# The feed-forward's weights prepared inside the loop's first iterations instead of ahead of the loop

## What was changed

The four attention weights are turned and split ahead of the loop, as before. The loads of the biases, and of the first two groups' x and context, are issued before those of the feed-forward's weights. VectorE quantises the first half of gate and up at the start of iteration 2, the second half and down at the start of iteration 3, and then takes the low parts; TensorE turns these tiles, and ScalarE takes their high parts, at the start of iteration 3, in the PSUM banks of scores and values in place of the ring's. The loop is cut at another place: what was the first half of each iteration is now the second half of the one before (its stages are one less, so DEPTH is 8, and the ring's list is turned the same way). The order of each engine's instructions is otherwise kept.

```diff
-DEPTH = 9
+DEPTH = 8
+    FFN_AT = 3
 # weight_tiles(): tiles of the feed-forward's weights
+            spare = [s_bank[:, 0, :], s_bank[:, 1, :], st_bank[:], pv_bank[:]]
-                    b = ring[:, len(tiles) % 4, :]
+                    b = spare[len(tiles) % 4]
 # sync
             for i, w in enumerate((w_v, w_o)):
                 sp.dma_start(c_in[:, i], rows(w)).then_inc(w_loaded, 16)
+            # bq_t, bk_t, bv_t, bo_t, gx, gf: then_inc(b_loaded, 16)
+            sp.wait_ge(w_ps, 4)
+            for g in range(2):
+                load_x(g)
+                load_c(g)
             # the 7 loads of w_gate, w_up, w_down: then_inc(c_loaded, 16)
-            # bq_t, bk_t, bv_t, bo_t, gx, gf: then_inc(c_loaded, 16)
-            sp.wait_ge(w_ps, 4)
 # load_residual(g), and product_A(g, 0) of gpsimd, for g == 0
+                    sp.wait_ge(w_ps, TILES)
 # scalar
-            act.wait_ge(c_loaded, 16 * C_LOADS)
+            act.wait_ge(b_loaded, 16 * B_LOADS)
+            weights_high(0, ATTENTION_TILES)
...
             for it in range(ITERS):
+                if it == FFN_AT:
+                    weights_high(ATTENTION_TILES, TILES)
 # vector
-            dve.wait_ge(c_loaded, 16 * C_LOADS)
-            for i in range(2):
-                quantise(gu_in[:, i * NH:(i + 1) * NH], qh, w_quant, STEPS * i, range(STEPS))
-            quantise(down_in, qh, w_quant, 2 * STEPS, range(STEPS))
+            def quantise_weights(i):
+                if i == 0:
+                    dve.wait_ge(c_loaded, 16 * C_LOADS)
+                quantise(gu_in[:, i * NH:(i + 1) * NH] if i < 2 else down_in, qh, w_quant, STEPS * i, range(STEPS))
+            weights_low(0, ATTENTION_TILES)
+            dve.wait_ge(b_loaded, 16 * B_LOADS)
...
             for it in range(ITERS):
+                if it == FFN_AT - 1:
+                    quantise_weights(0)
+                if it == FFN_AT:
+                    quantise_weights(1)
+                    quantise_weights(2)
+                    weights_low(ATTENTION_TILES, TILES)
 # tensor
+            def weights_T(first, end):
+                for n in range(first, end):
+                    _, _, sources, needs = weight_tiles()[n]
+                    pe.wait_ge(*needs)
+                    if n >= first + 4:
+                        pe.wait_ge(w_lo, n - 3)
+                    for d, src in sources:
+                        ins = pe.transpose(d, src, ident[:])
+                    ins.then_inc(w_ps, 1)
+                pe.wait_ge(w_lo, end)
+            weights_T(0, ATTENTION_TILES)
...
             for it in range(ITERS):
+                if it == FFN_AT:
+                    weights_T(ATTENTION_TILES, TILES)
```

More of the change, by code:

```diff
@@ L135, in flamingo_block @@
         w_loaded = sem("w_loaded")
+        b_loaded = sem("b_loaded")
         c_loaded = sem("c_loaded")
@@ L220, in group @@
             return g if 0 <= g < GROUPS else None
[L223 to L232, removed]
+        RING = [(5, attn_ready, 2, 1),
                 (2, kf_ready, 4, 4),
@@ L241, in flamingo_block @@
                 (6, gu_act, 8, 2),
-                (5, x1_ready, 1, 1)]
-        GU2, XNT, GU3, CT, GU4, DN, GU5, HT0, QP, OT0, KP, OT1, XQT, HT1, HT2, VP, AT, GU0, GU1, OP = range(20)
+                (5, x1_ready, 1, 1),
+                (6, gu_read, 4, 2),
+                (1, xnT_lo, 1, 1),
+                (6, gu_read, 4, 3),
+                (1, cT_lo, 1, 1),
+                (6, gu_act, 8, 6),
+                (8, o_ready, 1, 1),
+                (6, gu_read, 4, 4),
+                (7, hqT_lo, 4, 1),
+                (1, qf_ready, 4, 4)]
+        OT0, KP, OT1, XQT, HT1, HT2, VP, AT, GU0, GU1, OP, GU2, XNT, GU3, CT, GU4, DN, GU5, HT0, QP = range(20)
         GU_USE = [GU0, GU1, GU2, GU3, GU4, GU5]
@@ L289, in weight_tiles @@
                 for k, n, rows_ in hidden_tiles(k0 // 2):
-                    b = ring[:, len(tiles) % 4, :].rearrange("p (k t) -> p k t", k=2)[0:rows_, 0:n]
+                    b = spare[len(tiles) % 4].rearrange("p (k t) -> p k t", k=2)[0:rows_, 0:n]
                     hi = wdT[0][0:rows_, k:k + n, :]
@@ L297, in weight_tiles @@
             return tiles
-        C_LOADS = 13
+        B_LOADS = 6
+        C_LOADS = 7
+        ATTENTION_TILES = 4
+        TILES = len(weight_tiles())
         block = ctx.enter_context(nc.Block())
@@ L314, in _, with load_x, load_c @@
                 sp.dma_start(c_in[:, i], rows(w)).then_inc(w_loaded, 16)
+            sp.dma_start(bq_t[:], b_q.rearrange("(m p) -> p m", p=P), allow_slow_non_contiguous=True).then_inc(b_loaded, 16)
+            sp.dma_start(bk_t[:], b_k.rearrange("(m p) -> p m", p=P), allow_slow_non_contiguous=True).then_inc(b_loaded, 16)
+            sp.dma_start(bv_t[:], b_v.rearrange("(m p) -> p m", p=P), allow_slow_non_contiguous=True).then_inc(b_loaded, 16)
+            sp.dma_start(bo_t[:], b_o.rearrange("(o d) -> o d", o=1).broadcast_to([P, D])).then_inc(b_loaded, 16)
+            sp.dma_start(gx[:], g_xattn.rearrange("(o d) -> o d", o=1).broadcast_to([P, 1])).then_inc(b_loaded, 16)
+            sp.dma_start(gf[:], g_ffn.rearrange("(o d) -> o d", o=1).broadcast_to([P, 1])).then_inc(b_loaded, 16)
+            def load_x(g):
+                wait_from(sp, xnT_ps, g - 1)
+                sp.dma_start(x_in[:, g % 2], x_g[g]).then_inc(x_loaded[g % 2], 16)
+            def load_c(g):
+                wait_from(sp, cT_ps, g - 1)
+                sp.dma_start(c_in[:, g % 2], c_g[g]).then_inc(ctx_loaded[g % 2], 16)
+            sp.wait_ge(w_ps, 4)
+            for g in range(2):
+                load_x(g)
+                load_c(g)
             gu = gu_in.rearrange("p (t d) -> p t d", d=D)
@@ L323, in _ @@
             sp.dma_start(down_in.rearrange("p (t f) -> p t f", t=KD), w_down.rearrange("(t p) f -> p t f", p=P)).then_inc(c_loaded, 16)
[L324 to L329, removed]
-            sp.wait_ge(w_ps, 4)
-            def load_x(g):
-                wait_from(sp, xnT_ps, g - 1)
-                sp.dma_start(x_in[:, g % 2], x_g[g]).then_inc(x_loaded[g % 2], 16)
-            def load_c(g):
-                wait_from(sp, cT_ps, g - 1)
-                sp.dma_start(c_in[:, g % 2], c_g[g]).then_inc(ctx_loaded[g % 2], 16)
             def load_residual(g):
@@ L343, in load_residual @@
                 wait_from(sp, stored[r], 16 * (g // X1_BUFS))
+                if g == 0:
+                    sp.wait_ge(w_ps, TILES)
                 sp.dma_start(x1[:, r], x_g[g]).then_inc(x1_loaded[r], 16)
@@ L384, in _ @@
             for it in range(ITERS):
-                if (g := group(it, 5)) is not None:
-                    load_residual(g)
-                if (g := group(it, 0)) is not None:
+                if (g := group(it, 0)) is not None and g >= 2:
                     load_x(g)
@@ L406, in _ @@
                     store(g)
+                if (g := group(it, 4)) is not None:
+                    load_residual(g)
             for r in range(X1_BUFS):
@@ L478, in product_A @@
                     wait_from(pool, hqT_ps, 3 * (g - 1))
+                if g == 0:
+                    pool.wait_ge(w_ps, TILES)
                 nc.gpsimd.tensor_tensor(h[:, g % 2, b, 0:WIDE], u[:, 0:WIDE], yh[:, 0:WIDE], ALU.mult).then_inc(h_ready, 1)
@@ L494, in _ @@
             for it in range(ITERS):
[L495 to L500, removed]
                 if (g := group(it, 7)) is not None:
@@ L526, in _ @@
                     scale_of_squares(g, squares2, var_e2, neg2, rstd2, shift2, ln2, ln2_scale, xn2_ready)
+                if (g := group(it, 3)) is not None:
+                    split_max(g, 0)
+                if (g := group(it, 5)) is not None:
+                    block_scale(qx, xq_steps, g)
+                if (g := group(it, 6)) is not None:
+                    product_A(g, 1)
         @block.scalar
         def _(act):
-            act.wait_ge(c_loaded, 16 * C_LOADS)
+            act.wait_ge(b_loaded, 16 * B_LOADS)
             nc.scalar.activation(tx[:], gx[:], ACT.Tanh).then_inc(setup_act, 1)
@@ L534, in _, with weights_high @@
             nc.scalar.activation(xnT[0][:, :, 0:P], bv_t[:].unsqueeze(2).broadcast_to([P, KD, P]), ACT.Identity).then_inc(bias_v, 1)
[L535 to L538, removed]
+            def weights_high(first, end):
+                for n in range(first, end):
+                    act.wait_ge(w_ps, n + 1)
+                    for hi, psum in weight_tiles()[n][0]:
+                        nc.scalar.activation(hi, psum, ACT.Identity).then_inc(w_hi, 1)
+            weights_high(0, ATTENTION_TILES)
             nc.scalar.activation(hqT[1][LAST:P, KF - 1, :], ident[LAST:P, 0:1].broadcast_to([LAST, TOK]), ACT.Identity, scale=0.0)\
@@ L703, in _ @@
                     exponential(g, 2)
+                if (g := group(it, 6)) is not None:
+                    up_A(g, 0)
+                if (g := group(it, 1)) is not None:
+                    normalise(x_in[:, g % 2], x_in[:, g % 2], ln1_scale, rstd, shift, g, xnT_ps, xn_ready)
```

(210 more changed lines are left out.)

## The computation

```python
def fp4_quant_dequant(x):                  # blocks of 16 along the last dim
    scale = max(max(|xb|) / 6, 1e-12)
    return _GRID[searchsorted(_MID, |xb / scale|)] * sign(xb) * scale
def fp4_linear(x, w): return einsum(fp4_quant_dequant(x), fp4_quant_dequant(w))

x = x + tanh(g_xattn) * attention(layernorm(x), ctx, ctx, W_q, b_q, W_k, b_k, W_v, b_v, W_o, b_o)
n = layernorm(x)
h = silu(fp4_linear(n, w_gate)) * fp4_linear(n, w_up)
x = x + tanh(g_ffn) * fp4_linear(h, w_down)
```

## The kernel as it stood

| what | value |
|---|---|
| time, median of 3 (lowest to highest) | 1940.56 us (1940.05 to 1940.7) |
| the profiled execution: its time, its span | 1939.32 us, 1937.5 us |
| busy share of the span: PE, DVE, ACT, POOL | 95%, 91%, 70%, 65% |
| 0 to 16 us: PE, DVE busy | 3.65, 0.00 us |
| 16 to 46 us: PE, DVE busy | 0.00, 28.92 us |
| 46 to 57 us: PE, DVE busy; granted clock | 8.20, 8.41 us; 0.66 |
| 57 to 90 us: PE, DVE busy; granted clock | 16.97, 5.64 us; 0.66 |
| 90 to 120 us: PE, DVE busy; granted clock | 20.59, 12.46 us; 0.66 |
| 120 to 148 us: PE, DVE busy; granted clock | 22.86, 14.32 us; 0.82 |
| 148 to 176 us: PE, DVE busy; granted clock | 27.13, 19.47 us; 1.00 |
| 1000 to 1100 us: PE, DVE busy; granted clock | 100.00, 95.14 us; 1.00 |
| end of GpSimd's last fill in the setup | 15.46 us |

### Its profile

The page is one execution under the profiler, slowest core; times in us unless marked ns, Lnnn a source line. Parts: engine busy times, 40 slices in busy tenths (PEclk is TensorE's granted clock), DMA queues, the critical chain, the costliest instruction groups (busy, mean ns, idle before and its releaser), DMA issues.

```text
span 1937.5 us, 50315 instructions
## 1 busy us (share of the span) xinstructions
PE 1835.5 (95%) x18232; PEld 1662.3 (86%) x18232; DVE 1757.9 (91%) x2862; ACT 1365.1 (70%) x3349; POOL 1265.9 (65%) x1741
## 2 busy tenths in 40 slices
PE   1579999999999999999999999999999999999987
PEld 1568899999999999999999999989999999999876
DVE  6347999999999999999999999999999999999987
ACT  0457777777777777777777777777777777777652
POOL 2236776767676677767676767777677767676531
PEclk6679999999999999999999999999999999999998
DMA  2476556555654655566555545655655556455300
GB/s 91 96 144 139 115 120 133 124 115 129 127 127 113 134 123 126 116 137 123 119 123 129 124 114 133 127 124 115 134 124 122 119 126 134 116 125 117 67 24 22
DMA packets 206470, 226.32 MB, mean 117 GB/s; under 512 B 27280, under 2 KB 193680, under 8 KB 193936
## 3 DMA queue, kind: packets, MB, share of 16 engines
q1 hardware_dynamic: 199696, 221.53, 52.0%
q10 hardware_dynamic: 6528, 1.57, 0.4%
HBM read 154.34 MB, written 67.11 MB: 114 GB/s over the span
## 4 chain that ended last, share of the span: by engine, by line
PE 90%; DVE 5%; DMA 2%; ACT 1%; issue 1%; SPq 1%; POOL 0%; ACTq 0%; POOLq 0%; DVEq 0%
PE ring L916 56%; PE pv_bank L999 6%; PE st_bank L983 6%; PE s_bank L1011 6%; PE ring L938 6%; PE ring L1031 4%; PE ring L966 3%; PE ring L956 2%; DMA qs<-mT 1%; DVE qh_amax L718 1%; DMA ks<-k_scr 0%; DVE h L724 0%; PE pv_bank L973 0%; DVE h L737 0%; DMA gf<-in_g_ffn_dram 0%
## 5 line engine op out<-in xcount | busy, mean ns | idle before, releaser
L916 PE MATMUL ring<-wguT,xqT 128*128 128x512 f32 (+1 forms) x2304 | 587.6, 391 | 0.9 <-DVE hqT L741 0.7
L626 ACT ACTIVATE pr<-st_bank 128x512 f32<-128x512 f32 x512 | 308.2, 602 | 238.7 <-PE st_bank L983 181.9
L916 PEld LDWEIGHTS ring<-wguT,xqT 128*128 128x128 f32 x2304 | 400.5, 190 | 51.1 <-DVE xqT L741 1.1
L799 DVE TENSOR_REDUCE mneg<-s_bank 128x8 f32<-128x1024 f32 x256 | 309.2, 1208 | 59.6 <-PE s_bank L1011 59.4
L916 PE MATMUL ring<-wdT,hqT 128*128 128x256 f32 x1920 | 253.5, 284 | 0.0
L479 POOL TENSOR_TENSOR h<-u,yh 128x512 f32<-128x512 f32 x128 | 165.0, 1289 | 122.6 <-DVE u L778 107.4
L483 POOL TENSOR_TENSOR h<-u,yh 128x192 f32<-128x192 f32 x128 | 96.9, 757 | 225.9 <-DVE u L783 225.8
L916 PEld LDWEIGHTS ring<-wdT,hqT 128*128 128x128 f32 x1920 | 242.3, 191 | 0.0
L983 PE MATMUL st_bank<-qs,ks 99*128 99x128 bf16 x2048 | 203.3, 222 | 14.8 <-ACT pr L626 9.2
L1011 PE MATMUL s_bank<-ks,qs 96*128 96x128 bf16 x2048 | 159.5, 221 | 8.8 <-DMA ks<-k_scr 7.5
L983 PEld LDWEIGHTS st_bank<-qs,ks 99*128 99x128 bf16 x2048 | 127.1, 98 | 42.1 <-issue 13.0
(11 more groups left out here) (140 smaller groups left out, 4549.9 us busy)
## 6 DMA issues: line engine op xcount, KB each, us to landing
ks<-k_scr SPq DMA_DIRECT2D x384, 128.0 KB, 7.5
q_scr<-qparts SPq DMA_DIRECT2D x384, 64.0 KB
k_scr<-kparts SPq DMA_DIRECT2D x384, 64.0 KB
qs<-q_scr SPq DMA_DIRECT2D x64, 384.0 KB, 5.1
x_in<-in_x_dram SPq DMA_DIRECT2D x64, 256.0 KB, 3.3
c_in<-in_ctx_dram SPq DMA_DIRECT2D x64, 256.0 KB, 3.2
qs<-q_scr SPq DMA_DIRECT2D x64, 256.0 KB, 5.8
x<-in_x_dram SPq DMA_DIRECT2D x64, 256.0 KB, 2.7
```

The costliest lines, as they stand in the source:

```text
L626: nc.scalar.activation(pr[:, n % PR_BUFS], st_bank[:].rearrange("p (h t) -> p h t", h=4), ACT.Exp).then_inc(p_ready, 1)
L799: dve.tensor_reduce(mneg[:, b, 8 * (i % 2):8 * (i % 2) + 8], s_bank[:].rearrange("p j (h t) -> p (j h) t", t=SEQ), AX.X, ALU.max, negate=T ...
L916: ins = pe.matmul(dst, lhs[a][k], rhs[b][k], start=(first and k == 0 and i == 0), stop=(k == n - 1 and i == 2))
```

## Timing with the edit

Faster: a run takes 1.2% less time than it did.

| | before | after |
|---|---|---|
| median, lowest to highest (4 runs each) | 1940.3 us, 1939.37 to 1940.7 | 1916.46 us, 1914.64 to 1918.55 |
| ratio of the runs, 95% interval | | 0.9878 [0.9861, 0.9895] |
| the profiled execution: its time, its span | 1939.32, 1937.5 us | 1918.55, 1916.7 us |

The kernel is faster by 23.8 us, 1.2%. The prediction said 1921 us, 1912 to 1930. The two profiled executions differ by 20.8 us; the profiled one of after is the slowest of its four runs.

The account below looks back on a forecast made before the run. The prediction took TensorE, always busy, to bound the steady stretch, so only setup and fill move. The loop starts 39.8 us sooner, the fill takes part back, about 20 us stay: 1921 us, range 1912 to 1930.

Parts of the forecast that it names:

- The steady stretch is untouched: Steady loop: TensorE is busy all the time, each engine's order stays, so the change reaches nothing there.
- The setup's length: Ahead of the loop: setup ends at 17.3 us, after GpSimd's fills and about 1.8 us for bias; loop starts 39.8 sooner.
- A third of the quantising free: Fill, VectorE before the second xnT: 9.7 us of quantising fits a hole of 10.27 us at no cost.
- The stop of iteration 3: Fill: two thirds of quantising, 19.5 us from 37.8 to 57.3, then turning, 7 us, hold group 1's keys until 64.3.
- The way from keys to scores through DRAM: Fill: group 0's 23.7 us from keys to scores, repeated behind 64.3, puts group 1's scores at 88, before at 108.39.
- The clock: Both fills: granted clock of 0.66, adding some uncertainty either way.
- the prediction's way to a slower kernel: Loop: all 38 us of quantising and turning shows again, TensorE's clock costs 6 us more: 1945 us; slower 0.02.
- 20 us forecast: Whole kernel: about 20 us of the loop's 39.8 us earlier start stay as gain.

## Review

### Why the prediction was right

**The main cause.** The feed-forward weights' preparation kept the loop from starting until 57.06 us; with the attention's weights alone it starts at 17.56, 39.5 us sooner. Inside the first iterations the preparation takes 17.7 us of that back, by a row that each kernel has once per group, TensorE's turn of attn: with the preparation left out (constants in place of the weights; kernel 1899.85 us) that of group 60 stands at 1759.71 us, with the change at 1777.40, before the change at 1798.52. The remaining 21.1 us are complete at group 1 and stay to group 60. That the place of the preparation is the cause, and not the earlier loads of biases, x and context or the new cut of the loop, is shown by the kernel that has both but prepares ahead of the loop: 1939.61 us, ratio 1.002 [1.001, 1.003] to the kernel before, which took 1936.57 us on the same chip.

**The steady stretch is untouched: right.** 28.0 us pass per group before and after, and the distance of the two kernels doesn't change from group 1 to group 60.

**The setup's length, forecast 17.3 us, shift 39.8: right.** Measured 17.56 and 39.5. It ends when GpSimd's last fill is done (15.46 us) and the bias product behind it has run.

**A third of the quantising free, in a hole of 10.27 us that VectorE had ahead of group 1's xnT: mis-sized.** The prediction took 9.7 us from the setup's rows. It took 13.1 us (24.88 to 38.0), because GpSimd was splitting queries and keys of group 0 at the same time: the add and the subtract took 1.72 and 1.73 us, where the same steps took 0.89 each in the setup before and 0.89 again in iteration 3, when GpSimd was idle. The xnT of group 1 came 2.3 us later than the loop's shift alone would give, and the second quantising started at 39.93 instead of 37.8.

**The stop of iteration 3 (two quantisings and the turning, with group 1's keys behind them), forecast to end at 64.3 us: right within 1.3 us.** The two quantisings took 19.45 us (19.5 forecast) and the rest 6.2 (7 forecast), so the late start is what moved it; the keys of group 1 ran at 65.62.

**The way from keys to scores through DRAM, forecast 23.7 us from group 0: right within 1 us.** It took 22.7. Scores of group 1 came at 88.36 (88 forecast), 20.0 us sooner than before the change. That the forecast meets this row so closely is partly luck: the late start of the second quantising (2.1 us) was offset by the turning (0.8 us less) and by this way (1.0 us less).

Both steps were tested. With two quantisings left out the keys ran at 48.97 and the scores at 72.12, 16.7 and 16.2 us sooner, and group 60 stood 16.1 us sooner (kernel 1899.43 us). With the turning one iteration later (kernel 1910.89 us) the keys ran at 42.04 and the scores at 82.27, and by group 60's row 6.4 of the 17.7 us came back although VectorE had the same work in the fill. So removing the keys' wait alone frees about a third of what is given back, by the rows; the medians show less (below). What is left is a second limit close behind it, which the prediction did not look at: VectorE's row maxima of group 0 stand behind the quantising. TensorE waits 13.43 us for them in that kernel, and its next scores run at 64.12 us, 12.3 us later than in the kernel without the preparation.

**The clock.** The prediction expected a granted clock of 0.66 in both fills and feared that the stop would lower it. In the first 40 us of the loop it was 0.63 before the change and 0.74 after it, in the next 40 us 0.79 in both. Behind the stop, in which TensorE had been turning tiles from 60.20 us on, group 0's first scores took 0.62 us where the same instructions had taken 1.03 before the change. So these rows show nothing of the 6 us that, on the prediction's way to a slower kernel, the stop would have cost by TensorE's clock.

**20 us forecast, 23.8 measured in the medians: where the rest comes from stays open.** At group 60 the difference is 21.1, in the two profiled executions 20.8. These two are not the medians: the profiled execution of after, 1918.55 us, lies 2.1 above its median, that of before, 1939.32, lies 1.0 below its own. The executions between have no trace, so nothing shows whether their 3 us arise in the fill or at the end.

The end does differ between executions. From group 60's attn on it took 139.0 us before the change and 139.3 after it, but 136.1 to 137.2 in the four other kernels, which ran on another chip. The window views (from:to, length, then busy us and instructions of PE, PEld, DVE, ACT, POOL, then granted clock, DMA share, GB/s) of its first 60 us, first of before, then of after, then of the kernel with the preparation ahead of the loop:

```profile
1798.52:1828.52 30.00, 27.08 (x271) 23.20 (x269) 28.76 (x45) 18.32 (x45) 16.62 (x23) 1.00 0.44 90
1828.52:1858.52 30.00, 26.80 (x254) 23.25 (x253) 26.76 (x41) 16.67 (x40) 12.39 (x20) 0.94 0.07 20
```

```profile
1777.40:1807.40 30.00, 27.08 (x265) 23.08 (x263) 28.71 (x45) 18.31 (x45) 16.60 (x23) 0.96 0.45 90
1807.40:1837.40 30.00, 26.80 (x246) 22.82 (x244) 26.46 (x40) 15.91 (x39) 11.54 (x19) 0.93 0.06 20
```

```profile
1801.46:1831.46 30.00, 27.08 (x271) 23.20 (x269) 28.74 (x45) 18.29 (x45) 16.58 (x23) 1.00 0.45 90
1831.46:1861.46 30.00, 26.80 (x260) 23.32 (x259) 27.73 (x42) 17.97 (x46) 12.88 (x21) 1.00 0.06 20
```

TensorE was granted less than its full clock (it runs between two levels, 1.2 and 2.4 GHz) in the two executions of the first chip. But the end took as long before the change as after it, so it does not separate these two. And in the kernel without the preparation a stretch of it had 0.94 too, with 137.2 us in all. Whether the chip or the clock sets this length isn't shown.

**How exact the differences are.** Gains over the kernel before, in us, by the row of group 60 (one execution each, all against the one profile of before) and by the medians (each against the kernel before on its own chip):

| kernel | row of group 60 | medians |
|---|---|---|
| the change | 21.1 | 23.8 |
| without the preparation | 38.8 | 36.7 |
| two quantisings left out | 37.3 | 37.1 |
| turning one iteration later | 27.5 | 25.7 |
| preparation ahead of the loop | -2.9 | -3.0 |

They part by up to 2.7 us. So the preparation inside the loop costs 17.7 us by the rows and 12.9 by the medians, and turning one iteration later brings 6.4 or about 2. The order of the causes stands by either; their shares don't to the microsecond.

### What to carry to other kernels

Where a pipeline's steady stretch is full, an earlier start of the loop counts almost us for us (39.5 us of start gave 38.8 by the row of group 60 and 36.7 by the medians when the preparation was left out), and the gain can be read off one recurring row at any later group: here 21.1 us at group 1 and at group 60. Such a row is of one execution, so check it against the medians. Work moved from a setup into the fill is not free because engines idle there: find on each engine the first instruction that stands behind it (here the keys with their 22.7 us through DRAM, and the row maxima), and follow both chains, since removing the wait of one leaves that of the other. A hole in one engine's time may take less work than it looks when another engine works in it: here the 9.7 us of VectorE's steps took 13.1 beside GpSimd's.

### What the runs showed of the hardware that was not expected

Four of the five 16-bit steps of VectorE's quantising (an or, an and, a max with a product, an add and a subtract) took about twice as long or more while GpSimd worked; the and, which fell mostly between two of GpSimd's instructions, kept its 0.53 us. In the changed kernel, in iteration 2 beside GpSimd's splits: 1.74 us for the or, 1.72 for the add, 1.73 for the subtract, and GpSimd's split 1.80; in iteration 3 with GpSimd idle for 24.58 us: 0.89 for the or, and 0.89 for add and subtract, and in the fill before the change GpSimd's same split took 1.16, as it did in the kernel without the preparation. The kernel that turns one iteration later leaves GpSimd work beside the second quantising and shows it moving there. VectorE's timeline of that kernel, second quantising, third quantising:

```profile
48.05 1.73 DVE L757 TENSOR_TENSOR qh_v<-qh_v,qh_c 128x1408 bf16<-128x1408 bf16 x1
49.81 1.73 DVE L759 TENSOR_TENSOR qh_v<-qh_v,qh_c 128x1408 bf16<-128x1408 bf16 x1
...
59.45 0.89 DVE L757 TENSOR_TENSOR qh_v<-qh_v,qh_c 128x1408 bf16<-128x1408 bf16 x1
60.38 0.89 DVE L759 TENSOR_TENSOR qh_v<-qh_v,qh_c 128x1408 bf16<-128x1408 bf16 x1
```

GpSimd's timeline of the same kernel has the last two splits of group 1 at 47.60 to 50.8 us, beside the first pair, and nothing after them until 66.48:

```profile
47.60 1.43 POOL L475 TENSOR_TENSOR qparts<-qf,qparts 128x512 bf16<-128x512 f32 x1
49.00 1.80 POOL L475 TENSOR_TENSOR kparts<-kf,kparts 128x512 bf16<-128x512 f32 x1
```

The Trainium skill says on its page "SBUF — State Buffer", section "Who interferes with whom", that VectorE and GpSimd share one pair of ports, held by one instruction as an exclusive lock, that a VectorE instruction with two SBUF inputs contends with a GpSimd one that reads SBUF, and that one in a 2-port mode contends with GpSimd too. By that rule, the traces agree: 1.73 against 0.89 us for an add of two SBUF inputs, with and without GpSimd's subtracts beside it, and both engines' instructions got longer. That the ports are the reason is the page's account; the runs show the durations.
